# Attention orders, the split of x, the tile loads and the low halves of expert weights in a linear-attention and mixture-of-experts kernel

## The chip, the core and the metric

One core of a Trainium2 chip runs the whole program. Its engines are TensorE (PE, with its weight loads PEld), VectorE (DVE), ScalarE (ACT), GpSimd (POOL) and SyncE (SP), which here only issues DMAs. Each engine works through its own list of instructions in order and waits on semaphores. The metric is the device time of the program in microseconds, the median of several runs.

## What is computed

8 sequences of 512 tokens by 256 channels in fp32. First gated linear attention with 2 heads of 128 (cut from the reference):

```python
x = x + attn(layernorm(x))
#   q = silu(x @ Wq.T); f = sigmoid(x @ Wk.T); log_f = log_sigmoid(f); k = 1 - f; v = x @ Wv.T
#   S = exp(log_f_t)[:, None] * S + k_t[:, None] * v_t[None, :];  o_t = q_t @ S      (512 steps)
#   out = rmsnorm(o, norm_w) @ Wo.T
```

Then a mixture of 8 experts, of which each token takes 2:

```python
x = x + ffn(layernorm(x))
#   gate = xf @ gate_w; weights, sel = top_k(gate, k=2); weights = softmax(weights)
#   h = swiglu(dense_1_w @ xf + dense_1_b)       g * sigmoid(1.702 g) * (v + 1), g and v clipped at 9
#   y = dense_2_w @ h + dense_2_b;  out = sum of the 2 chosen y by their weights
```

## The kernel before

**Precision.** Activations and weights of the large products are split into a high and a low fp16 half; each product is the sum of high x high, high x low and low x high (`three`, line 377, and `up`, line 550).

**Attention stage.** The sequences go through a pipeline of five steps, one sequence per step and iteration: `t` statistics of x, `n` normalise, split and transpose x, `p` projections and scan, `m` outputs, norm, output projection and residual, `r` routing and dispatch of the rows. In iteration c these work on sequences a2 = c+3, a1 = c+2, a = c+1, b = c, z = c-1. On each engine `one(j, c)` gives the order of these steps by hand (lines 496, 624, 867, 1031). The decay scan runs over chunks of 64 and 128 tokens: VectorE scans the products of decays (L751), takes middle and end of each chunk (L753, L754), multiplies queries by decays (L771), and inverts the decays of each head (L775); GpSimd multiplies keys by them (L1049). Small steps of routing (`route_a` L814, `route_b` L831) are chains of short VectorE instructions, each waiting for the last. Layer norm is mean and variance (L727, L730), the inverse root on GpSimd (L1025 to L1029), and a subtract and multiply on VectorE (L739 for the first, L864 for the second). x is split in SBUF: high half by ScalarE (L671), low half by GpSimd (L1079); TensorE transposes both (L374), ScalarE copies them out (L621).

**Expert weights.** In each of the 8 m steps three chunks of 128x1024 fp32 arrive in `wst`; ScalarE multiplies one by 256 in place (L608), rounds it to fp16 (L610), and GpSimd subtracts for the low half (L1054). SyncE refills a buffer when its low half is done.

**Dispatch and plan.** GpSimd scatters each token's row (256 high and 256 low fp16 values, token number, two weights, expert number; 1040 bytes) twice into `dispatched_rows`, sorted by expert (L1043, 8 instructions a sequence). After the last one VectorE works out a plan of 39 tiles, 32 of 256 rows and 7 of 128.

**Tile stage.** For each tile SyncE loads its rows (L349, 4 buffers). TensorE transposes high and low halves (L546, 8 instructions, 4 in a half tile), one tile ahead; ScalarE copies them to `xT` (L701). `up` is 48 products (L559), ScalarE does silu and the linear part (L707, L709), VectorE clips, multiplies and splits (L993 to L1000), `down` of the tile before is 26 products (L569, L573), VectorE scales by the weight of the token (L1006), and GpSimd adds the rows into `out` by an indirect DMA (L1126, 2 instructions, 1 in a half tile). GpSimd copies token numbers and weights out of each row (L1109, L1110) and works out the weight (L1115 to L1121). SyncE loads tile i once the transposes and the copies of tile i-4 are done.

## Time and profile before

| | |
|---|---|
| median of 3 runs | 702.38 us (701.31 to 706.05) |
| profiled execution, its own time | 699.41 us |
| its span, first to last instruction | 697.6 us |
| PE / DVE / ACT / POOL busy | 568.8 / 460.9 / 325.4 / 445.5 us |
| mean granted clock of TensorE | 0.913 of full |
| chain of waits, share of the span | PE 52%, DVE 29%, issue 8%, POOL 5% |
| first load of a tile of rows issued | 345.94 us after the span's start |

The program has two stages. Up to about 342 us the sequences run through the attention; from 346 us the tiles. The chain of waits is the work that ended last, followed backwards: in the tiles it lies on PE's L559 (28% of the span) and L573 (14%), in the attention mostly on VectorE's lines. In a timeline row the first number is the start, the second the duration, and "x4" says how many instructions are merged. In a row of a window the five busy times are those of PE, PEld, DVE, ACT and POOL. The granted clock is 1.00 at 2.4 GHz and 0.50 at 1.2 GHz.

### The profile page before, as it was taken

The numbers are of one execution on the slowest core, as the hardware profiler recorded it, in microseconds if no ns is written. First come the engines' busy times: TensorE is split into PE (matmuls) and PEld (weight loads), VectorE is DVE, ScalarE is ACT, GpSimd is POOL, SyncE is SP. The second block draws the span as 40 slices with busy tenths as digits, with TensorE's granted clock in tenths as the row PEclk, the third lists the DMA queues.
The fourth block names the chain that finished last, engine by engine and source line by source line (L and its number), as shares of the span: only waits on it lengthen the run. The fifth ranks groups of instructions, "written<-read, shape, count | busy, mean of one in ns | idle before, by whom it ended". The sixth has DMA issues, their size and how long they took to land.

```text
span 697.6 us, 15603 instructions
## 1 busy us (share of the span) xinstructions
PE 568.8 (82%) x4647; PEld 467.7 (67%) x4648; DVE 460.9 (66%) x873; ACT 325.4 (47%) x589; POOL 445.5 (64%) x493
## 2 busy tenths in 40 slices
PE   1789878686868697773099999999999999999883
PEld 0368566665666676663078888888888888887662
DVE  6779999999999989845335555555555555545331
ACT  4355727373655646142065554444444444444431
POOL 3033848676767676758416677777777777776632
PEclk9988989797979888885589999999999999999998
DMA  8102323333332334333623333333343433333311
GB/s 246 62 1 61 122 91 114 130 110 125 113 113 92 114 99 115 100 86 118 201 76 46 58 60 60 57 59 61 61 61 61 61 61 50 64 48 47 47 17 23
DMA packets 43053, 57.33 MB, mean 82 GB/s; under 512 B 4226, under 2 KB 37506, under 8 KB 43010
## 3 DMA queue, kind: packets, MB, share of 16 engines
q1 hardware_dynamic: 29716, 38.96, 19.4%
q0 software_dynamic: 13296, 17.83, 15.4%
q8 instruction: 24, 0.39, 0.2%
q14 instruction: 17, 0.14, 0.1%
HBM read 32.10 MB, written 24.68 MB: 81 GB/s over the span
## 4 chain that ended last, share of the span: by engine, by line
PE 52%; DVE 29%; issue 8%; POOL 5%; DMA 2%; ACT 2%; SPq 0%; POOLq 0%; DVEq 0%; ACTq 0%
PE ps L559 28%; PE ps L573 14%; DVE ff L775 4%; DVE ff L751 3%; DVE chosen L824 3%; PE ps L546 2%; PE ps L569 2%; DVE xs L739 2%; POOL dispatched_rows L1043 2%; PE ps L382 2%; DVE sm L800 1%; DVE xn L864 1%; DVE st L727 1%; DVE xr L856 1%; DVE at L785 1%
## 5 line engine op out<-in xcount | busy, mean ns | idle before, releaser
L559 PE MATMUL ps<-xT,wes 128*128 128x256 f16 (+1 forms) x1872 | 203.3, 265 | 1.1 <-issue 0.9
L559 PEld LDWEIGHTS ps<-xT,wes 128*128 x1872 | 172.5, 98 | 24.9 <-issue 2.9
L1126 POOL DMA_INDIRECT out<-x2T,token x71 | 116.7, 1644 | 93.4 <-DVE x2T L1006 76.1
L1043 POOL DMA_INDIRECT dispatched_rows<-rows,dest x64 | 66.1, 1033 | 52.7 <-issue 30.3
L701 ACT ACTIVATE xT<-ps 128x1024 f16<-128x1024 f16 (+1 forms) x39 | 37.0, 948 | 121.1 <-PE ps L546 121.1
L993 DVE TENSOR_SCALAR ff<-ff 128x1024 f32<-128x1024 f32 (+1 forms) x20 | 12.9, 644 | 98.5 <-ACT ff L709 98.5
L993 DVE TENSOR_SCALAR at<-at 128x1024 f32<-128x1024 f32 (+1 forms) x19 | 12.9, 680 | 76.5 <-ACT at L709 76.5
L1054 POOL TENSOR_TENSOR wes<-wst,wes 128x1024 f16<-128x1024 f32 (+1 forms) x24 | 56.5, 2356 | 9.7 <-ACT wes L610 9.4
L573 PE MATMUL ps<-wes,ots 128*128 x432 | 53.4, 273 | 0.0
L707 ACT ACTIVATE kk<-ps,b1s 128x256 f32<-128x256 f32 (+1 forms) x80 | 36.3, 453 | 36.5 <-PE ps L559 34.5
L775 DVE RECIPROCAL ff<-ff 128x512 f32<-128x512 f32 x16 | 52.9, 3341 | 0.1
L573 PE MATMUL ps<-wes,xn 128*128 x420 | 51.9, 273 | 0.0
L1109 POOL COPY token<-rows 128x2 int32<-128x2 int32 (+1 forms) x39 | 46.2, 1185 | 6.2 <-DMA rows<-dispatched_rows 6.2
L707 ACT ACTIVATE qq<-ps,b1s 128x256 f32<-128x256 f32 (+1 forms) x76 | 34.8, 458 | 32.9 <-PE ps L559 32.9
L382 PE MATMUL ps<-xT,wp 128*128 128x512 f16 x192 | 46.3, 395 | 1.1 <-ACT xT L621 1.1
L461 PE MATMUL ps<-wos,ots 128*128 128x256 f32 x128 | 46.6, 543 | 0.0
L1110 POOL COPY meta<-rows 128x6 f32<-128x6 f32 (+1 forms) x39 | 45.4, 1165 | 0.0
L573 PEld LDWEIGHTS ps<-wes,ots 128*128 128x128 f16 x432 | 39.3, 98 | 8.4
L573 PEld LDWEIGHTS ps<-wes,xn 128*128 128x128 f16 x420 | 38.2, 98 | 8.2
L461 PEld LDWEIGHTS ps<-wos,ots 128*128 128x128 f32 x128 | 36.1, 289 | 7.8
L546 PE MATMUL ps<-chs,rows 128*128 128x128 f16 x284 | 23.1, 224 | 21.8 <-DMA rows<-dispatched_rows 21.8
L671 ACT ACTIVATE xhl<-xs 128x1024 f16<-128x1024 f32 x8 | 8.4, 1055 | 62.8 <-DVE xs L739 62.8
(155 smaller groups left out, 1200.7 us busy)
## 6 DMA issues: line engine op xcount, KB each, us to landing
wst<-we SPq DMA_DIRECT2D x24, 512.0 KB, 3.7
rows<-dispatched_rows SPq DMA_DIRECT2D x32, 260.0 KB, 2.7
xs<-x SPq DMA_DIRECT2D x8, 512.0 KB, 3.7
xr<-x SPq DMA_DIRECT2D x8, 512.0 KB, 3.6
out<-xr SPq DMA_DIRECT2D x8, 512.0 KB, 3.2
dispatched_rows<-pads SPq DMA_DIRECT2D x9, 260.0 KB, 3.2
out<-x2T,token POOLq DMA_INDIRECT x71, 3.9
dispatched_rows<-rows,dest POOLq DMA_INDIRECT x64, 3.0
```

The source lines that it names most:

```text
L382: mm = pe.matmul(o, lhs(a, k), rhs(c, k), start=n == 0, stop=n == len(terms) - 1)
L461: mm = pe.matmul(bank(c // 2)[:, c % 2 * D:(c % 2 + 1) * D], ots[:, h, chunk(c)], wos[:, h, :], start=h == 0, stop=h == NH - 1)
L546: mm = pe.transpose(bank16(4 + i.par)[:, (2 * part + k) * i.rows + s * P:(2 * part + k) * i.rows + (s + 1) * P], row_buffer(rows, i)[:, s, ...
L559: mm = pe.matmul(bank(j)[:, g * RT:g * RT + i.rows], lhs, xTm(i)[:, 2 * c + k, :], start=n == 0, stop=n == len(terms) - 1)
L573: mm = pe.matmul(o, hhl(i)[:, a, j, s * P:(s + 1) * P], rhs, start=False, stop=j == FJ - 1 and (a, c) == (0, 1))
L707: act.activation(silu_of(i)[:, q, :], bank(q)[:, 0:i.rows], ACT.Silu, bias=b1s[:, bass.ds(e * 2 * FJ + q, 1)], scale=ALPHA / (SX * SW)).th ...
L775: dve.reciprocal(f, f).then_inc(S["re_done"], 1)
L1043: pool.indirect_dma_start(rows_dram, bass.IndirectOffsetOnAxis(ap=dest[:, z.par, i, c_:c_ + 1], axis=0), rows_i[:, z.par, c_, :], None).th ...
L1054: pool.tensor_tensor(wes[:, 1, bass.ds(m * WCH, WCH)], wst[:, slot], wes[:, 0, bass.ds(m * WCH, WCH)], ALU.subtract).then_inc(S["we_low"], 1)
L1109: pool.tensor_copy(token[:, i.slot, 0:i.parts], row_buffer(rows_i, i)[:, :, D]).then_inc(S["meta_ready"], 1)
L1110: pool.tensor_copy(m, row_buffer(rows32, i)[:, :, D + 1:D + 4]).then_inc(S["meta_ready"], 1)
L1126: pool.indirect_dma_start(out, bass.IndirectOffsetOnAxis(ap=token[:, z.slot, s:s + 1], axis=0), y_of(z)[:, s], None, compute_op=ALU.add).t ...
```

## The change

- **Orders.** `one` is reordered on each engine. On VectorE the states (`states`) come first and are those of b, not of a; the scan comes before `route_a`, which now stands behind both reciprocals. On TensorE `states` follows the K projection, V stands ahead of the output projection, keys and scores alternate by head. On ScalarE the two key sigmoids stand behind the decays.
- **x split from PSUM.** TensorE transposes the normalised fp32 x (8 instructions for 16). ScalarE rounds the transposed x in PSUM to the high half, VectorE subtracts it from PSUM for the low half (`low_half`).
- **Normalisation** of both layer norms moves to ScalarE with scale and bias by row; GpSimd works out the bias in two more small instructions a norm.
- **Scan.** The first decay of each chunk goes straight to `resets` by a ScalarE instruction, so the copy and memset go; the copies L753 and L754 go.
- **Routing.** The cast of the chosen experts (L824) goes; two comparisons read the indices directly.
- **Expert weights.** ScalarE scales and rounds in one pass; the low half moves from GpSimd to VectorE as one scalar_tensor_tensor (`low_weights`).
- **Tile loads.** SyncE loads the rows by a DMA that transposes on its way (`dma_start_transpose`), straight into the layout that `up` reads, and token, weights and expert by a second DMA of 16 bytes a row. L546, L701, L1109 and L1110 go. The load of tile i now waits until the scatter of tile i-4 has landed (`added`) and `up` of tile i-4 is done.

Cut to its core, in the order SyncE, TensorE, ScalarE, VectorE, GpSimd:

```diff
-            return t[:, i.slot // 2, i.slot % 2 * SR:i.slot % 2 * SR + i.parts]
+        def starts(t):
+            return t[:].rearrange("p (g t) -> p g t", t=HALF)[:, :, 0]
+        def rest(t):
+            return t[:].rearrange("p (g t) -> p g t", t=HALF)[:, :, 1:HALF]
         def xTm(i):
-            return flat(xT)[:, i.par * 4 * RT:i.par * 4 * RT + 4 * i.rows].rearrange("p (q t) -> p q t", t=i.rows)
+            return flat(rows)[:, i.slot * 4 * RT:i.slot * 4 * RT + 4 * i.rows].rearrange("p (q t) -> p q t", t=i.rows)
+        def meta(i, dt):
+            return flat(xT).bitcast(dt)[:, i.slot * SR * 4:i.slot * SR * 4 + i.parts * 4].rearrange("p (s w) -> p s w", w=4)
...
-                    wait_apart(sp, ("xl_ready", b.upto(1, 2)),
+                    wait_apart(sp, ("t1_done", b.upto(1, 2)),
                                    ("ss_done", b.upto(1)))
...
-                wait_apart(sp, ("tx_done", i.upto(1, -3)),
-                               ("meta_ready", i.upto(2, -6)))
+                wait_apart(sp, ("g1_done", i.upto(FJ, -3 * FJ)),
+                               ("added", i.upto_parts(16, 4)))
                 row = sp.value_load(roff[0:1, bass.ds(i.n, 1)], min_val=0, max_val=SPARE)
-                sp.dma_start(row_buffer(rows_i, i), rows_dram[bass.ds(row, i.rows), :].rearrange("(s p) n -> p s n", p=P)).then_inc(xg_in[i.slot], 16)
+                sp.dma_start_transpose(xTm(i), rows16_dram[bass.ds(row, i.rows), 0:2 * D]).then_inc(xg_in[i.slot], 16)
+                sp.dma_start(meta(i, I32), rows_dram[bass.ds(row, i.rows), D:D + 4].rearrange("(s p) n -> p s n", p=P)).then_inc(xm_in[i.slot], 16)
...
-                        mm = pe.transpose(bank16(part)[:, k * L + c * P:k * L + (c + 1) * P],
-                                          xhl[:, part, c, k * P:(k + 1) * P], identh)
+                        mm = pe.transpose(bank(k)[:, chunk(c)], xs[:, b.par, c, k * P:(k + 1) * P], ident)
...
-                        wait(pe, "sig_k", b.upto(2 * NH, 2 * h + 2))
+                        wait(pe, "sig_k", b.upto(2 * NH, NH + h + 1))
...
             def one(j, c):
                 t, n, p, m, r = stages(c)
                 a2, a1, a, b, z = (Seq(j, c + 3 - q) for q in range(5))
-                last = m and not p
                 if p:
                     project_heads(a, 1, "kp_done")
+                if m:
+                    states(b)
                 if r:
                     transposed_x2(z, last=not p)
                 if p:
                     project_heads(a, 0, "qp_done")
-                if r and p:
+                if m:
+                    outputs(b)
+                if r:
                     gates(z, last=not m)
                 if m:
-                    outputs(b)
-                if r and not p:
-                    gates(z, last=not m)
-                if r and not last:
-                    ranks(z)
-                if m:
                     squares(b)
-                    mixed(b, last=not p)
-                if r and last:
-                    ranks(z)
                 if p:
                     project_v(a)
+                if m:
+                    mixed(b, last=not p)
+                if r:
+                    ranks(z)
+                if n:
+                    transposed_x(a1)
                 if p:
-                    scores(a)
-                    keys(a)
-                if n:
-                    transposed_x(a1, 0)
-                    transposed_x(a1, 1)
-                if p:
-                    states(a)
+                    for h in range(NH):
+                        keys(a, h)
+                        scores(a, h)
...
-            def tile_transposed(i):
...
             def up(i, e):
-                pe.wait_ge(S["xtc_ready"], i.upto(1))
+                pe.wait_ge(xg_in[i.slot], i.turn * 16 + 16)
...
-            def split_weights(b, q, slot):
+            def high_weights(b, q, slot):
                 m = b.n * CPS + q
                 act.wait_ge(st_in[slot], (CPS * b.j + (CPS * b.c + q) // 2) * 16 + 16)
-                act.activation(wst[:, slot], wst[:, slot], ACT.Copy, scale=SW).then_inc(S["we_scaled"], 1)
-                act.wait_ge(S["we_scaled"], m + 1)
-                act.activation(wes[:, 0, bass.ds(m * WCH, WCH)], wst[:, slot], ACT.Copy).then_inc(S["we_high"], 1)
...
-                wait(act, "t1_done", a.upto(2, part + 1))
+                act.activation(wes[:, 0, bass.ds(m * WCH, WCH)], wst[:, slot], ACT.Copy, scale=SW).then_inc(S["we_high"], 1)
+            def normalise1(a):
+                act.wait_ge(S["rstd1"], a.upto(2))
+                for c in range(C):
+                    act.activation(xs[:, a.par, c], xs[:, a.par, c], ACT.Identity, bias=sh1[:, c:c + 1], scale=rs1[:, c:c + 1])\
+                        .then_inc(S["xn_ready"], 1)
...
+            def high_half(a):
+                act.wait_ge(S["t1_done"], a.upto(1))
                 wait(act, "vp_done", a.upto(2, 0))
-                act.activation(xT[:, part], bank16(part).rearrange("p (k t) -> p k t", t=L), ACT.Copy)\
-                    .then_inc(S["xT_ready"], 1)
+                act.activation(xT[:, 0], ps[:, 0:KD, :], ACT.Copy).then_inc(S["xT_ready"], 1)
...
-                        wait(act, "kt_done", a.upto(NH, 0))
+                    act.wait_ge(S["sig_k"], a.upto(2 * NH, NH))
+                    act.activation(starts(resets), starts(ff), ACT.Sigmoid).then_inc(S["dec_ready"], 1)
+                    act.activation(rest(dd), rest(ff), ACT.Sigmoid).then_inc(S["dec_ready"], 1)
+                    wait(act, "a_done", a.upto(NH, 0))
+                    wait(act, "kt_done", a.upto(NH, 0))
+                    for h in range(NH):
                         act.activation(kk[:, h], bank(2 + h), ACT.Sigmoid, scale=-1 / (SX * SW)).then_inc(S["sig_k"], 1)
-                if p:
-                    act.wait_ge(S["sig_k"], a.upto(2 * NH))
-                    act.activation(ff[:], ff[:], ACT.Sigmoid).then_inc(S["dec_ready"], 1)
...
+                    high_weights(b, 0, slot(0))
+                    high_weights(b, 1, slot(1))
+                if r:
+                    wait(act, disp[z.par], z.half * (2 * C * 16))
+                    act.activation(rows[:, z.par, :, 0:D], xn2[:], ACT.Copy).then_inc(S["rowhi_ready"], 1)
+                if n:
+                    normalise1(a1)
                 if r:
                     act.wait_ge(S["route_a"], z.upto(ROUTE_A))
                     for i, sign in enumerate((1, -1)):
...
+                if n:
+                    high_half(a1)
+                if m:
+                    high_weights(b, 2, slot(2))
...
+                if m:
+                    normalise2(b)
...
+            def scan(a):
+                dve.wait_ge(S["dec_ready"], a.upto(2))
+                dve.tensor_tensor_scan(ff[:], dd[:], resets[:], 0.0, ALU.mult, ALU.add).then_inc(S["scan_done"], 1)
...
-                dve.tensor_copy(dmid[:], d[:, :, 0, HALF - 1]).then_inc(S["mid_done"], 1)
-                dve.tensor_copy(dend[:], d[:, :, 1, HALF - 1]).then_inc(S["mid_done"], 1)
-                dve.wait_ge(S["mid_done"], a.upto(3, 2))
-                dve.reciprocal(rmid[:], dmid[:]).then_inc(S["rmid_done"], 1)
-                dv, mv = dend[:].rearrange("p (h c) -> p h c", c=C), dmid[:].rearrange("p (h c) -> p h c", c=C)
-                dve.tensor_tensor(gg[:], dv[:, :, 0:C - 1], mv[:, :, 1:C], ALU.mult).then_inc(S["mid_done"], 1)
+                dve.reciprocal(rmid[:], d[:, :, 0, HALF - 1]).then_inc(S["rmid_done"], 1)
...
+            def low_half(a):
+                dve.wait_ge(S["xT_ready"], a.upto(2, 1))
+                dve.tensor_tensor(xT[:, 1], ps[:, 0:KD, :], xT[:, 0], ALU.subtract).then_inc(S["xT_ready"], 1)
...
-                step(dve.tensor_copy(chosen[:].rearrange("p i c -> p c i"), lidx[:, :, 0:2]))
-                experts = const("eidx").unsqueeze(1).unsqueeze(1).broadcast_to((P, 2, C, E))
-                step(dve.tensor_tensor(onehot[:], experts, chosen[:].unsqueeze(3).broadcast_to((P, 2, C, E)), ALU.is_equal))
+                experts = const("eidx").unsqueeze(1).broadcast_to((P, C, E))
+                for i in range(2):
+                    step(dve.tensor_tensor(onehot[:, i], experts, lidx[:, :, i:i + 1].broadcast_to((P, C, E)), ALU.is_equal), hold=i == 1)
...
+            def low_weights(b, q):
+                m, slot = b.n * CPS + q, (CPS * b.c + q) % 2
+                dve.wait_ge(S["we_high"], m + 1)
+                dve.scalar_tensor_tensor(out=wes[:, 1, bass.ds(m * WCH, WCH)], in0=wst[:, slot], scalar=SW,
+                                         in1=wes[:, 0, bass.ds(m * WCH, WCH)], op0=ALU.mult, op1=ALU.subtract).then_inc(S["we_low"], 1)
...
-                last = m and not p
+                if m:
+                    states(b)
                 if p:
-                    decays(a)
-                if r:
-                    route_a(z)
-                if p:
+                    scan(a)
                     queries(a)
-                if r and not last:
-                    route_b(z)
-                if p:
-                    dve.wait_ge(S["qt_ready"], a.upto(1))
+                    middles(a)
+                    scaled_queries(a)
                     inverse_decays(a, 0)
                 if m:
                     dve.wait_ge(S["ss_done"], b.upto(1))
                     dve.tensor_scalar(ssv[:], bank(4)[:, 0:C], 1 / D, EPS_RMS, ALU.mult, ALU.add).then_inc(S["ssv_ready"], 1)
                 if p:
                     inverse_decays(a, 1)
+                if m:
+                    low_weights(b, 0)
+                if r:
+                    route_a(z)
+                if m:
+                    residual(b)
+                    dve.wait_ge(S["x2_ready"], b.upto(C))
+                    wait(dve, "rstd2", b.upto(2, 0))
+                    row_stats(b, xr, st2, mv2, "ln2_stats", "ln2_mv")
+                if r:
+                    route_b(z)
+                if m:
+                    low_weights(b, 1)
                 if n:
-                    normalise1(a1)
-                if m:
-                    residual(b)
+                    low_half(a1)
                 if p:
                     masks(a)
                 if m:
-                    dve.wait_ge(S["x2_ready"], b.upto(C))
-                    row_stats(b, xr, st2, mv2, "ln2_stats", "ln2_mv")
+                    low_weights(b, 2)
                 if t:
                     stats1(a2)
-                if r and last:
-                    route_b(z)
-                if m:
-                    normalise2(b)
-                if p:
-                    states(a)
...
+                if m:
+                    root_mean_square()
+                if r:
+                    low_rows()
+                if p:
+                    divided_keys(0)
+                    divided_keys(1)
+                if m:
+                    rstd(b, mv2, "ln2_var", rs2, sh2, "rstd2", "ln2_mv", "xn2_ready")
+                if r:
                     wait_apart(pool, ("route_b", z.upto(ROUTE_B)), ("rowlo_ready", z.upto(1)), ("tok_ready", z.upto(1)))
                     dispatch(0)
                     dispatch(1)
...
+                    rstd(a2, mv1, "ln1_var", rs1, sh1, "rstd1", "ln1_mv", "xn_ready")
                 if r:
                     dispatch(3)
...
-                    wait_apart(pool, (xg_in[i.slot], i.turn * 16 + 16),
-                                     ("added", i.upto_parts(16, 4)))
-                    m = meta[:, i.slot, 0:i.parts]
-                    pool.tensor_copy(token[:, i.slot, 0:i.parts], row_buffer(rows_i, i)[:, :, D]).then_inc(S["meta_ready"], 1)
-                    pool.tensor_copy(m, row_buffer(rows32, i)[:, :, D + 1:D + 4]).then_inc(S["meta_ready"], 1)
-                    pool.wait_ge(S["meta_ready"], i.upto(2))
```

VectorE, one iteration of the attention loop, from the first reciprocal of sequence a, with the waits. Before:

```order
L775 RECIPROCAL ff<-ff 128x512 [waits qt_ready]
L884 TENSOR_SCALAR ssv<-ps 128x4 [waits ss_done]
L775 RECIPROCAL ff<-ff 128x512
L737 REGISTER_ALU
L739 TENSOR_SCALAR xs<-xs,mv,rs 128x256 [waits rstd1]
L739 TENSOR_SCALAR xs<-xs,mv,rs 128x256 x3
L852 ISA [waits rms_ready]
L855 ISA [waits xr_in]
L856 SCALAR_TENSOR_TENSOR xr<-ps,rms,xr 128x256 [waits y_done]
```

After the change (ff, wes, lmax are the decays, the expert weights, the top gate values):

```order
L757 RECIPROCAL ff<-ff 128x512 [waits qt_ready]
L860 TENSOR_SCALAR ssv<-ps 128x4 [waits ss_done]
L757 RECIPROCAL ff<-ff 128x512 [waits qt_ready]
L834 ISA
L835 ISA [waits we_high]
L835 SCALAR_TENSOR_TENSOR wes<-wst,wes 128x1024
L802 MAX lmax<-ps 128x8 [waits lg_done]
L802 MAX lmax<-ps 128x8 x3
L248 ISA
L805 MAX_INDEX lidx<-lmax,ps 128x8 [waits route_a]
L805 MAX_INDEX lidx<-lmax,ps 128x8 x3
```

The four normalising instructions and the residual stood behind the reciprocals; now a low half of weights and `route_a`, which used to stand ahead of the queries, do.

TensorE in the tile stage, from the end of `down` of one tile to the start of `up` of the next, with the waits. Before:

```order
L569 MATMUL ps<-b2s,ones 128x256
L573 MATMUL ps<-wes,ots 128x256 x12
L546 MATMUL ps<-chs,rows 128x128 [waits xtc_ready,xg_in3]
L546 MATMUL ps<-chs,rows 128x128 x7
L581 TENSOR_LOAD etab
L581 ISA x2
L559 ISA [waits sv_ready,xtc_ready]
L559 MATMUL ps<-xT,wes 128x256 x2
```

After the change:

```order
L560 MATMUL ps<-b2s,ones 128x256
L564 MATMUL ps<-wes,ots 128x256 x12
L570 TENSOR_LOAD etab
L570 ISA x2
L550 ISA [waits sv_ready,xg_in2]
L550 MATMUL ps<-rows,wes 128x256 x2
L550 ISA
L550 MATMUL ps<-rows,wes 128x256
L550 ISA
```

The eight transposes between `down` and `up` are gone, and `up` waits for the load itself (xg_in2) in place of ScalarE's copy (xtc_ready).

## Rows read from the trace of the kernel before

**Rows 1.** The page, part 1: busy time, share of the span, instructions.

```profile
PE 568.8 (82%) x4647; PEld 467.7 (67%) x4648; DVE 460.9 (66%) x873; ACT 325.4 (47%) x589; POOL 445.5 (64%) x493
```

**Rows 2.** Windows: PE, PEld, DVE, ACT, POOL busy, clock, DMA, GB/s.

```profile
175.00:212.00 37.00, 28.79 (x196) 23.64 (x194) 35.58 (x76) 19.55 (x29) 26.64 (x24) 0.86 0.36 115
420.00:620.00 200.00, 200.00 (x1841) 168.24 (x1840) 105.08 (x137) 98.20 (x201) 151.60 (x180) 1.00 0.38 59
```

**Rows 3.** Timeline: three of the eight products of queries and decays.

```profile
30.49 1.22 DVE L771 TENSOR_TENSOR qt<-qq,ff 128x1024 f32<-128x1024 f32 x1
...
91.14 1.22 DVE L771 TENSOR_TENSOR qt<-qq,ff 128x1024 f32<-128x1024 f32 x1
...
275.61 1.23 DVE L771 TENSOR_TENSOR qt<-qq,ff 128x1024 f32<-128x1024 f32 x1
```

**Rows 4.** Timeline of one sequence: VectorE steps that go, one of GpSimd.

```profile
211.85 3.46 DVE L739 TENSOR_SCALAR xs<-xs,mv,rs 128x256 f32<-128x256 f32 x4
...
223.10 1.38 DVE L864 TENSOR_SCALAR xn<-xr,mv,rs 128x256 f32<-128x256 f32 x4 [0.21 <-POOL rs L1029]
...
229.38 1.92 DVE L753 COPY dmid<-ff 128x8 f32<-128x8 f32 x1
...
233.37 4.71 DVE L824 CAST chosen<-lidx 128x8 f32<-128x8 uint32 x1
...
235.92 2.12 POOL L1054 TENSOR_TENSOR wes<-wst,wes 128x1024 f16<-128x1024 f32 x1
```

**Rows 5.** Groups and timeline: the nearest rows to what is added.

```profile
L1000 DVE TENSOR_TENSOR ots<-xs,ots 128x1024 f16<-128x1024 f32 (+1 forms) x20 | 22.4, 1119 | 0.7
...
215.22 1.65 DVE L856 SCALAR_TENSOR_TENSOR xr<-ps,rms,xr 128x256 f32<-128x256 f32 x4
...
L707 ACT ACTIVATE kk<-ps,b1s 128x256 f32<-128x256 f32 (+1 forms) x80 | 36.3, 453 | 36.5 <-PE ps L559 34.5 <-DVE xn L1000 1.8
...
L775 DVE RECIPROCAL ff<-ff 128x512 f32<-128x512 f32 x16 | 52.9, 3341 | 0.1
```

**Rows 6.** Windows and timeline: the clock, one product at either level.

```profile
238.00:239.00 1.00, 0.30 (x11) 0.31 (x12) 0.93 (x5) 0.33 (x3) 0.04 (x1) 0.50 0.00 0
248.00:249.00 1.00, 1.00 (x6) 0.75 (x6) 1.00 (x2) 0.00 (x0) 1.00 (x2) 0.93 0.37 133
...
242.51 6.48 PE L461 MATMUL ps<-wos,ots 128*128 128x256 f32 x16
...
307.64 3.70 PE L461 MATMUL ps<-wos,ots 128*128 128x256 f32 x16
```

**Rows 7.** The chain of waits in one full tile: start, duration, what.

```profile
501.53 5.24 PE ps L559 x48
...
510.03 0.45 PE ps L546 x8
```

**Rows 8.** The chain of waits between two half tiles.

```profile
663.18 0.22 PE ps L546 x4
663.40 0.24 issue
```

**Rows 9.** The page, parts 3 and 6, and the timeline: loads and scatters.

```profile
q1 hardware_dynamic: 29716, 38.96, 19.4%
...
rows<-dispatched_rows SPq DMA_DIRECT2D x32, 260.0 KB, 2.7
...
out<-x2T,token POOLq DMA_INDIRECT x71, 3.9
...
511.74 0.87 DVE L1006 TENSOR_SCALAR x2T<-ps,wrow 128x256 f32<-128x256 f32 x2
...
515.53 1.97 POOL L1126 DMA_INDIRECT out<-x2T,token  x1 [0.30 <-issue]
```

**Rows 10.** The timeline: the first load of a tile, its first product.

```profile
345.94 6.64 SPq L349 DMA_DIRECT2D rows<-dispatched_rows  x6
...
351.41 6.64 PE L559 MATMUL ps<-xT,wes 128*128 128x256 f16 x48
```

253 lines of the change are left out of this document (92 added, 161 removed).

## The prediction

> **What bounds the kernel now.** I read the page first. TensorE is busy 82% of the span and VectorE 66% [rows 1], but these are means over two stages with different limits, so the windows come next [rows 2]. In 37 us of the attention VectorE is busy 35.6, TensorE 28.8, GpSimd 26.6, ScalarE 19.6: VectorE is the bound. In 200 us of full tiles TensorE is busy all the time, VectorE half of it. So a saving in the attention counts if it is VectorE's, one in the tiles if it is TensorE's.
>
> The pace of the attention is the distance between the products L771, one a sequence [rows 3]: from the third to the eighth 275.61 - 91.14 = 184.5 us, or 36.9 a gap; the first two gaps, 30.49 to 91.14, take 60.7. The timeline shows what VectorE does in a gap [rows 4]. The cast of 8 numbers per partition (L824) takes 4.71 us; it ends as GpSimd's subtraction for the weights (L1054, 235.92 to 238.04) ends, and the copy L753 of as few takes 1.92. So these are waits for GpSimd, not work. While the cast stands TensorE has nothing, and its granted clock falls to 0.50 (1.2 GHz), back at 2.4 GHz only ten us later: the same 16 products of L461 take 6.48 us at the low level and 3.70 at the high one [rows 6].
>
> In the tiles the chain of waits is all TensorE [rows 7]: 48 products from 501.53, the transposes of the next tile from 510.03 for 0.45, together 8.95 a tile.
>
> **The attention.** Out of VectorE's gap go L739 3.46, L864 1.38, L753 1.92 and L824 4.71 [rows 4], 11.5 us. In come three subtractions of weights of 128x1024: nearest is L1000, also 1024 elements with fp16 out, 1.12 each [rows 5], 3.4 together; one low half of x out of PSUM, between that 1.12 and the 1.65 of four quarters of as many elements from PSUM (L856) [rows 5], taken at 1.3; and a second small comparison, about 0.2, an estimate from the short steps of the trace. Net 11.5 - 4.9 = 6.6, so 36.9 becomes 30.3. Nothing else reaches that. TensorE's 28.8 per gap [rows 2] hold the stretch at half speed; ten us of them at 1.2 GHz could be five at 2.4, and without the stall of the cast it has no reason to fall: some 24. ScalarE loses three scaling passes and two full ones over x, and gains eight quarter passes of about 0.45 (L707, [rows 5]): 19.6 stays about 20. GpSimd loses three subtractions of 2.12 and that of x, 8.5 us, and gains two short steps a norm: about 19. Its other steps still block short VectorE copies now and then, and a first-of-its-kind order waits somewhere; I add 0.7 and take **31.0 a gap** (ends: 29.5, the sum with no stall, and 34.5, where half of the gain goes into new waits).
>
> I walked one iteration through the new order, engine by engine; the covers hold, with little room in two places. The K projection of the next sequence needs `low_half`, which stands behind the low weights and `route_b`; behind K come the states, and VectorE's next iteration begins with them. VectorE has the masks, a low half of weights and the statistics of x in between, which I estimate at under 1 us more than K and the states take on TensorE. The query sigmoids now follow the key sigmoids; by my estimate they land within 1 us of the end of VectorE's scan. The transposes of x are now fp32 but half as many. The refill of the weight buffers waits for VectorE's low half in place of GpSimd's; no chunk is wanted sooner than it lands. Past the third product five gaps follow, the last without statistics of x (1.8 less): 4 x 31.0 + 29.2 = 153.2 for 184.5, **-31.3**.
>
> The start: setup steps of VectorE now stand behind the split of the first sequence, so its scan waits for them, +1.4. The first gap is a chain through the two reciprocals of 3.34 [rows 5] and loses about 2; the second has norms and weights but no routing and loses about 5.8. Together **-6.4** (from -12 to 0). The end, from the eighth product (275.61) to the first load of a tile (345.94) [rows 3, 10], is 70.3: with few sequences left, TensorE waits longer between its steps and runs at the low clock, and GpSimd's 8 scatters of the sixth sequence now stand ahead of the low rows of the seventh. Against that the cast and a normalisation go. I take **-1.3** (from -6 to +4).
>
> **The tiles.** The transposes go from the bound: 32 x 0.45 [rows 7] = 14.4. In a half tile 0.22 of transposes and 0.24 of issue behind them stand in the chain [rows 8]: 7 x 0.46 = 3.2. Together **-17.6**, if the load is there in time. ScalarE's copy out and GpSimd's two copies had slack. From the first load to the first product 5.47 us pass now [rows 10], of which the landing is 2.7 [rows 9], the rest transposes, copy and their waits; with a landing of 3.5 it is 4.0, **-1.5**.
>
> Now the new wait. Take T as the start of a tile's first product and p as the time of a tile. The `up` two tiles on begins at 510.48 [rows 7]; the products of `down` are scaled by 512.61, 2.1 later, the second scatter is issued at 515.53, 5.0 later, and has landed 3.9 after that [rows 9]: T + 2p + 8.9. Then SyncE needs about 1 us for the row number and the issue, and the load takes L; the tile four later starts at T + 4p. So p can't be below (9.9 + L) / 2. With p = 8.5 nothing is lost up to L = 7.1. Behind the waiting load on SyncE stand only the small second load and the next tile's; who waits for them is TensorE.
>
> No row shows a transposing load. Below, L is bounded by the plain load of the same bytes from the same queue, 2.7. Above, if the pieces were of 32 bytes (my assumption), 8,192 of them at this queue's mean time a packet, 19.4% x 16 x 697.6 / 29,716 = 73 ns over 16 engines [rows 9], it is 37 us. I take 3.5, by the row of the same bytes, rows and queue. The page "VectorE: DVE Perf Modes" of the Trainium skill, section "The three transpose paths", gives 1309 ns for 128x128 in bf16 through the DMA; a tile of 256 rows is eight of those, and one after the other they would take 10.5 us, which no row here shows. By that p would be 10.2 and the tiles' term 32 x 1.25 - 3.2 = +37 in place of -17.6, a total of 698.
>
> **The sum.** -31.3 - 6.4 - 1.3 - 17.6 - 1.5 = -58.1 from the profiled execution's 699.4 is 641.3. The median of the runs, 702.4, lies 3.0 above that execution, so **644**.
>
> **Rivals.** First, *the attention gains half*: the new order waits at K or at the queries, or TensorE waits long enough before K to fall to the low clock. Against it stands the slack above; for it, how little it is. 34.5 a gap is 5 x 3.5 = 17.5 more: 662, range 655 to 675. Second, *the transposing load is late but not ruinous*, L from 7.1 to 10.7: each us above 7.1 costs 0.5 a full tile, 16 us in all, up to the whole gain, 645 to 702. Third, on the other side, *the transposing load takes over 10.7 us*: the chain up, down, scatter, load, up then sets the pace, and that load has replaced a transpose of 0.45 us. At L = 14, p = 11.95, 3.45 more for each of 32 tiles: 644 + 110 = 754. It decides from p = 10.3, where 32 x 1.8 eats the gain of 58, L = 10.7. For it: scattering each row over 128 partitions is far more pieces than a plain load has, and the scatter of tile i-4 is now in the chain. Against it: the bytes are 30 GB/s, where the attention moves 115 [rows 2], and 16 engines share them. The Trainium skill's figure above lies just short of the point of no gain. That the transposing load is instead a plain one can't be; fourth, *all covers hold*, 29.5 a gap and a short start: below 622.
>
> **Chances.** Forecast (622 to 655) 0.58; first rival 0.19; second 0.08, of which 0.03 end within 1%; third 0.11; fourth 0.04. A measurement of this kernel can tell about 1% from no change. Faster by more than 1%: 0.58 + 0.19 + 0.05 + 0.04 = 0.86; within 1% 0.03; slower 0.11. The range 622 to 672 leaves out the third, most of the second and the fourth, 0.19.
>
> **What would show it.** Gaps of L771's successor of about 31 us, with no cast over 1 us in them and the clock at 1.00 through the output projection: the attention term. A tile period near 8.5 us, TensorE busy throughout, and a landing of the transposing load under 7.1: the tile term. A first load near 307 us: all of the stage ahead of it. The prediction is wrong if TensorE waits in each tile for the DMA, or if VectorE sits idle at the states or queries for more than 2 us a gap.

## The result, and the profile after

The changed kernel takes 655.36 us (median of four runs, 652.86 to 656.38), the kernel before 703.0 (701.31 to 706.05): a ratio of 0.931, 95% interval 0.927 to 0.936. The forecast was 644, with a range of 622 to 672. Two later series of the same kernel on other occasions gave 651.25 and 655.44. The profiled execution took 654.47 and its span is 652.6; against the span of 697.6 before, that is 45.0 less, where the sum had 58.1. The first load of a tile is issued at 317.06, where the prediction named 307.

The page of after, part 1, for [rows 1]:

```profile
PE 542.7 (83%) x4299; PEld 443.5 (68%) x4300; DVE 430.1 (66%) x809; ACT 280.9 (43%) x582; POOL 395.8 (61%) x415
```

Two windows with the columns of [rows 2], one gap of the attention from product to product, and 200 us of tiles:

```profile
182.66:213.74 31.08, 26.28 (x190) 22.13 (x189) 29.75 (x67) 18.53 (x34) 22.58 (x23) 0.89 0.43 136
420.00:620.00 200.00, 196.25 (x1771) 162.15 (x1768) 109.96 (x147) 77.19 (x192) 146.58 (x148) 1.00 0.44 61
```

VectorE is still the bound of the attention (29.75 of 31.08), TensorE that of the tiles (full tiles keep it busy without a break; the 3.75 us missing from 200 lie in the half tiles after 592). The product of queries and decays, L771 before, is L752 now. Its third to fifth and its last start in the timeline, for [rows 3]:

```profile
84.43 1.23 DVE L752 TENSOR_TENSOR qt<-qq,ff 128x1024 f32<-128x1024 f32 x1
115.86 1.23 DVE L752 TENSOR_TENSOR qt<-qq,ff 128x1024 f32<-128x1024 f32 x1
151.40 1.23 DVE L752 TENSOR_TENSOR qt<-qq,ff 128x1024 f32<-128x1024 f32 x1
...
243.41 1.23 DVE L752 TENSOR_TENSOR qt<-qq,ff 128x1024 f32<-128x1024 f32 x1
```

The five gaps are 31.4, 35.5, 31.3, 31.1 and 29.7, 159.0 together for a forecast of 153.2. One of them is 4.2 longer than its neighbours. The timeline of that gap, VectorE and then GpSimd, shows why:

```profile
120.41 3.34 DVE L757 RECIPROCAL ff<-ff 128x512 f32<-128x512 f32 x1
123.67 6.14 DVE L835 SCALAR_TENSOR_TENSOR wes<-wst,wes 128x1024 f32 x1
129.73 0.38 DVE L802 MAX8 lmax<-ps 128x8 f32<-128x8 f32 x4
...
123.01 1.06 POOL L1030 TENSOR_TENSOR rms<-ssv,cfs 128x4 f32<-128x4 f32 x1
124.04 2.12 POOL L1034 TENSOR_TENSOR rows<-xn,rows 128x1024 f16<-128x1024 f32 x1
126.10 0.19 POOL L1036 COPY rows<-cfs 128x4 int32 x1
126.25 2.47 POOL L1026 TENSOR_TENSOR kk<-kk,ff 128x512 f32<-128x512 f32 x2
```

The subtraction for the low weights, L835, takes 1.16 to 1.23 elsewhere. Here it starts at 123.67, while GpSimd computes, and ends 1.1 us after GpSimd's run does (128.72). The gaps that look well have the same in small, in both directions:

```profile
190.46 1.16 DVE L835 SCALAR_TENSOR_TENSOR wes<-wst,wes 128x1024 f32 x1
192.77 1.38 DVE L808 TENSOR_TENSOR onehot<-cfs,lidx 128x32 f32<-128x32 f32 x2
...
188.41 2.12 POOL L1034 TENSOR_TENSOR rows<-xn,rows 128x1024 f16<-128x1024 f32 x1
190.48 1.18 POOL L1036 COPY rows<-cfs 128x4 int32 x1
191.63 2.47 POOL L1026 TENSOR_TENSOR kk<-kk,ff 128x512 f32<-128x512 f32 x2
```

GpSimd's copy of four numbers, L1036, takes 1.18 and ends with VectorE's L835, where it took 0.19 above. The two comparisons L808 (0.30 when alone) take 1.38 and end with GpSimd's products L1026 at 194.1.

The tiles, for [rows 7]: no transposes, and TensorE's `up` starts every 8.49 us with no wait ahead of it. The load of a tile is one transposing transfer; SyncE's row is its issue. The last two rows are the first load and its product, for [rows 10].

```profile
498.46 5.40 PE L550 MATMUL ps<-rows,wes 128*128 128x256 f16 x48
506.95 5.40 PE L550 MATMUL ps<-rows,wes 128*128 128x256 f16 x48
...
500.23 1.25 SPq L353 DMA_TRANSPOSE rows<-dispatched_rows  x1
...
317.06 1.35 SPq L353 DMA_TRANSPOSE rows<-dispatched_rows  x1
320.42 4.88 PE L550 MATMUL ps<-rows,wes 128*128 128x256 f16 x22 [19.47 <-DMA rows<-dispatched_rows]
```

The DMA view of 400 to 560 us has the queue's packets, MB and share of the 16 engines, and the median from issue to landing, for [rows 9]:

```profile
q1 hardware_dynamic: 25097, 5.03, 16.9%
...
rows<-dispatched_rows SPq DMA_TRANSPOSE x19, 3.1
```

### The profile page after: what moved, and what is told of

Read it like the earlier page. It is cut to its first block, busy times and chain, and to the rows that moved or that the text cites. A ratio compares the mean times of both kernels' runs of the same rounds, so it can differ in the third digit from the quotient of the medians.

```text
span 652.6 us, 14709 instructions
## 1 busy us (share of the span) xinstructions
PE 542.7 (83%) x4299; PEld 443.5 (68%) x4300; DVE 430.1 (66%) x809; ACT 280.9 (43%) x582; POOL 395.8 (61%) x415
## 4 chain that ended last, share of the span: by engine, by line
PE 55%; DVE 28%; issue 6%; DMA 4%; ACT 3%; SPq 2%; POOL 1%; DVEq 0%; POOLq 0%; ACTq 0%
PE ps L550 29%; PE ps L564 14%; DVE ff L757 6%; PE ps L386 3%; DVE wes L835 3%; DVE st L712 2%; PE ps L560 2%; DVE onehot L808 2%; DVE ff L725 2%; DVE xr L844 2%; DVE qt L752 1%; DMA out<-x2T,xT 1%; DVE qq L746 1%; PE ps L379 1%; DMA qt<-wqkv 1%
## 5 line engine op out<-in xcount | busy, mean ns | idle before, releaser
L550 PE MATMUL ps<-rows,wes 128*128 128x256 f16 (+1 forms) x1872 | 203.3, 266 | 21.0 <-DMA rows<-dispatched_rows 19.7
L550 PEld LDWEIGHTS ps<-rows,wes 128*128 x1872 | 174.3, 98 | 45.6 <-issue 22.8
L1082 POOL DMA_INDIRECT out<-x2T,xT x71 | 114.9, 1618 | 91.5 <-DVE x2T L985 72.3
L1071 POOL TENSOR_TENSOR wrow<-xT,pt 128x2 f32<-128x2 f32 (+1 forms) x39 | 56.4, 1447 | 9.7 <-DMA xT<-dispatched_rows 9.7
L386 PEld LDWEIGHTS ps<-xT,wp 128*128 128x128 f16 x192 | 18.7, 103 | 34.8 <-issue 9.1
L696 ACT ACTIVATE ff<-ps,b1s 128x256 f32<-128x256 f32 (+1 forms) x80 | 35.7, 446 | 0.0
L1075 POOL TENSOR_TENSOR wrow<-wrow,xT 128x2 f32<-128x2 f32 (+1 forms) x39 | 33.6, 861 | 3.3
L696 ACT ACTIVATE at<-ps,b1s 128x256 f32<-128x256 f32 (+1 forms) x76 | 34.2, 450 | 0.0
L835 DVE SCALAR_TENSOR_TENSOR wes<-wst,wes 128x1024 f16<-128x1024 f32 (+1 forms) x24 | 33.8, 1411 | 0.6
L985 DVE TENSOR_SCALAR x2T<-ps,wrow 128x256 f32<-128x256 f32 x71 | 31.2, 477 | 2.2 <-PE ps L564 1.5
```

Source lines behind the costliest of these rows:

```text
L386: mm = pe.matmul(o, lhs(a, k), rhs(c, k), start=n == 0, stop=n == len(terms) - 1)
L550: mm = pe.matmul(bank(j)[:, g * RT:g * RT + i.rows], lhs, xTm(i)[:, 2 * c + k, :], start=n == 0, stop=n == len(terms) - 1)
L696: act.activation(value_of(i)[:, q, :], bank(q)[:, RT:RT + i.rows], ACT.Identity, bias=b1s[:, bass.ds(e * 2 * FJ + (FJ + q), 1)], scale=SH ...
L835: dve.scalar_tensor_tensor(out=wes[:, 1, bass.ds(m * WCH, WCH)], in0=wst[:, slot], scalar=SW, in1=wes[:, 0, bass.ds(m * WCH, WCH)], op0=AL ...
L985: dve.tensor_scalar(y_of(z)[:, s], bank(6 + z.par)[:, s * D:(s + 1) * D], wrow[:, z.slot, 1, s:s + 1], None, ALU.mult).then_inc(S["y_ready ...
L1071: pool.tensor_tensor(same, m[:, :, 3], ef, ALU.subtract).then_inc(S["w_ready"], 1)
```

## Experiments on the tiles

**The tile stage alone.** The kernel before with the change's tile stage and nothing else of it.

```diff
-    sp.dma_start(row_buffer(rows_i, i), rows_dram[bass.ds(row, i.rows), :]...)
+    sp.dma_start_transpose(xTm(i), rows16_dram[bass.ds(row, i.rows), 0:2 * D])...
+    sp.dma_start(meta(i, I32), rows_dram[bass.ds(row, i.rows), D:D + 4]...)
     # and no tile_transposed on TensorE, no copy out on ScalarE
```

> The kernel before with only the tile stage of the change: the transposing row loads and the 16 bytes a row beside them, no transposes on TensorE, no copy out on ScalarE; the attention is the old one. The theory that the two parts of the change add up: 32 x 0.45 + 7 x 0.46 + 1.5 = 19.1 less, so 703.0 - 19.1 = 684 (680 to 688), tile period 8.5, attention gaps unchanged at about 36.9. The rival, that the load starts late for the tile stage only after the new attention: another tile period than the 8.49 seen after the change.

Measured 685.96 against 703.94 beside it, 18.0 less, ratio 0.974 (0.971 to 0.976). The tile period is 8.49, and the five gaps of the attention are 184.4 us for 184.5. From the first load of a tile (350.17) to the end of the span pass 335.2 us; in the changed kernel it is 335.5, in the one before 351.7. So the new tile stage is worth the same behind either attention, 16.1 to 16.4 us in the traces and 18.0 in the medians; the rest of the 48, some 30, is the attention's, by subtraction: the new attention was not run with the old tile stage.

**The chain behind the load.** Each load waits for the scatter of one tile later.

```diff
-    ("added", i.upto_parts(16, 4))
+    ("added", i.upto_parts(16, 3))
```

> The changed kernel, in which a tile's load waits for the scatter of one tile later (the tile three before it in place of four). By the prediction's chain (up, down, scatter, load, up) the time of a tile can then not be below 9.9 + L, with L = 3.2 as the trace after shows 13.1 us, 4.6 more for each of 32 full tiles: 655 + 147 = 802, some more for the half tiles (800 to 830). If 13.1 comes out, the 9.9 is right and the free landing time of 7.1 us with it. The rival, that the scatter is not in the chain or lands sooner: under 11 us a tile, under 740.

Measured 765.52 in a single execution, a miss: 11.97 us a tile (381.68 to 573.26 for 16 tiles), not 13.1. TensorE waits in every second tile:

```profile
491.42 7.08 PE L550 MATMUL ps<-rows,wes 128*128 128x256 f16 x48 [5.12 <-DMA rows<-dispatched_rows]
...
501.59 5.40 PE L550 MATMUL ps<-rows,wes 128*128 128x256 f16 x48
515.28 7.08 PE L550 MATMUL ps<-rows,wes 128*128 128x256 f16 x48 [5.03 <-DMA rows<-dispatched_rows]
```

The scatter of a tile does not hang on the `up` two tiles on, as the prediction had it, but on the end of its own `down`, which TensorE reaches before it waits. With w for one `up` and one `down` (8.5 at the high clock, 10.2 with a slow `up` as at 491.42) the chain is w + 9.9 + L for two tiles here: 10.2 + 9.9 + 3.2 = 23.3, measured 23.9. In the changed kernel it has three tiles of time: 3p is at least 8.5 + 9.9 + L. That gives the same 7.1 us of free landing, but a us above costs a third of a us a tile, not half.

**More loads a tile.** Five, then three transposing loads per tile, all but one into buffers that nobody reads; TensorE waits for all.

```diff
+    for q in range(4):        # second kernel: range(2)
+        sp.dma_start_transpose(spare(i, q), rows16_dram[bass.ds(row, i.rows), 0:2 * D]).then_inc(xg_in[i.slot], 16)
-    pe.wait_ge(xg_in[i.slot], i.turn * 16 + 16)
+    pe.wait_ge(xg_in[i.slot], (i.turn * 16 + 16) * 5)        # * 3
```

> The changed kernel, in which each tile's rows are loaded by five transposing loads in place of one (four of them into buffers that nobody reads) and TensorE waits for all five. The prediction says that a landing time is free up to 7.1 us and costs half of what is above. If the five go out one behind the other at the 1.25 us that one takes to issue, the last lands 3.2 + 4 x 1.25 = 8.2 after the first is issued, a tile takes 9.05 and the total is 655 + 32 x 0.56 = 673 (665 to 680). Rival one, that they share the DMA engines and finish together inside 7.1: 655 to 658. Rival two, that each waits for the one before, 5 x 3.2 = 16: 13 us a tile, about 800.

> The changed kernel with three transposing loads a tile in place of one, TensorE waiting for all three. Five took 10.0 us from the first issue to the last landing, since issues got longer (1.25 to 1.84) and landings too (4.2). Three should take 2.7 of issue and 3.5 of landing, 6.2, under the 7.1 that the prediction called free: a tile stays at 8.5 and the total within 3 us of the changed kernel. The rival, that the free time is less than 7.1: with L = 6.2 and the chain 1 us longer than read, 3p = 18.4 + 1 + 6.2 gives 8.53, no more than 2 us; only a chain 3 us longer shows, 3p = 27.6, 9.2 a tile and 22 us in all.

Both missed: 739.3 (1.050 of before, 1.046 to 1.053) and 684.46 (0.970, 0.965 to 0.974). With five loads, the DMA view of 400 to 560 us (a queue's packets, MB and share of 16 engines; then the median landing of the scatters):

```profile
q1 hardware_dynamic: 84893, 20.14, 79.6%
...
out<-x2T,xT POOLq DMA_INDIRECT x30, 5.1
```

With three, the timeline of one tile's loads and of the `up` that waits for them:

```profile
483.51 1.25 SPq L356 DMA_TRANSPOSE rows<-dispatched_rows  x1
484.80 1.30 SPq L358 DMA_TRANSPOSE qt<-dispatched_rows  x1
486.14 1.31 SPq L358 DMA_TRANSPOSE vv<-dispatched_rows  x1
...
491.25 5.41 PE L555 MATMUL ps<-rows,wes 128*128 128x256 f16 x48 [0.28 <-DMA vv<-dispatched_rows]
```

The second takes 29.0 more than the changed kernel beside it. With three loads L, from the first issue to the last landing, is 7.7 and not 6.2, and the scatter lands in 4.9 instead of 3.9: 3p = 8.5 + 10.9 + 7.7 = 27.1 gives 9.0 a tile; measured 9.18 (381.20 to 573.88 for 21 tiles). With five, 79.6% of the 16 engines' time in 10.7 us a tile is 1.7 us of all 16 for each load; L is 10.0, the scatter 5.1, and 3p = 29.6 gives 9.9; measured 10.7, some of it TensorE's low clock (a tile of 7.08). So the three-tile form of the chain holds, and several transposing loads slow each other and the scatters. In the changed kernel, with one load a tile, 16.9% of 160 us for 19 loads is 1.4 us of all 16 engines for each, its small second load included (11.7% and 18 loads, or 1.0, for the plain ones before). That the engines' time is what they share fits these shares; no run tries it by itself. In the changed kernel the load issued at 500.23 has landed 3.5 us before its `up`.

## Experiments on the attention

**Without the cast.** The kernel before, its comparison reading the indices themselves.

```diff
-    step(dve.tensor_copy(chosen[:]..., lidx[:, :, 0:2]))
-    step(dve.tensor_tensor(onehot[:], experts, chosen[:]..., ALU.is_equal))
+    for i in range(2):
+        step(dve.tensor_tensor(onehot[:, i], experts, lidx[:, :, i:i + 1]..., ALU.is_equal), hold=i == 1)
```

> The kernel before without the cast of the chosen experts (L824): the comparison with the expert numbers reads the indices themselves, in two halves, as in the change; all else is old. Theory A, that VectorE and GpSimd exclude each other for every VectorE operation that reads or writes SBUF on all its operands, so that whatever stands there waits until GpSimd's run of subtractions ends: the comparisons take over the 4.71 us of the cast, the time stays within 3 us of 703. Theory B, as in the prediction, that it is the cast of few numbers that waits: some 4.5 us go from each of six or seven gaps, 672 to 680.

699.16 against 703.94, ratio 0.994 (0.992 to 0.996): 4.8 less, far from theory B and somewhat more than the 3 that theory A allowed. The five gaps of its trace are 183.8 us for 184.5, so most of the 4.8 is not in them; where it comes from is not shown. The comparisons took over the wait of the cast [rows 4], in four sequences 4.20 to 4.83 for two of them:

```profile
158.97 4.20 DVE L825 TENSOR_TENSOR onehot<-cfs,lidx 128x32 f32<-128x32 f32 x2
...
195.32 4.71 DVE L825 TENSOR_TENSOR onehot<-cfs,lidx 128x32 f32<-128x32 f32 x2
...
232.01 4.83 DVE L825 TENSOR_TENSOR onehot<-cfs,lidx 128x32 f32<-128x32 f32 x2
```

So it is not the cast that waits, but what stands there while GpSimd has subtractions in a row. In the changed kernel those subtractions of 2.12 have left GpSimd; the next experiment puts them back.

**The weights' low halves back on GpSimd**, in the changed kernel, with ScalarE's scaling pass.

```diff
-    dve.scalar_tensor_tensor(out=wes[:, 1, ...], in0=wst[:, slot], scalar=SW, in1=wes[:, 0, ...], ...)
+    act.activation(wst[:, slot], wst[:, slot], ACT.Copy, scale=SW)
+    pool.tensor_tensor(wes[:, 1, ...], wst[:, slot], wes[:, 0, ...], ALU.subtract)
```

> The changed kernel with one part undone: ScalarE scales each chunk of weights in place and then copies its high half, and GpSimd subtracts (2.12 a chunk), two chunks behind the products for the keys and one behind the first norm. Theory A, that VectorE waits out GpSimd's runs: VectorE loses 3 x 1.2 = 3.6 of work a gap, GpSimd grows from about 24 to 30 of 31 us, and the waits of comparisons and of small steps behind the longer runs take back what is saved and more: 655 to 670. Theory B, that only VectorE's own work counts: gaps of 31.3 - 3.6 = 27.7, 655 - 7 x 3.6 = 630 (627 to 635).

670.64, where the changed kernel beside it takes 651.25: 19.4 more, though VectorE has 3.6 us less to do a gap: theory A, just over its 670. The gaps are 33 to 35 us, and the small steps of `route_b` show it (lines of that kernel); GpSimd's two subtractions run from 203.52 to 207.72:

```profile
203.93 1.75 DVE L825 CAST dest<-place 128x8 int32<-128x8 f32 x1
205.59 0.16 DVE L828 CAST rows<-lidx 128x4 f32<-128x4 uint32 x1
205.66 2.09 DVE L829 TENSOR_SCALAR rows<-wsig 128x4 f32<-128x4 f32 x1
...
203.52 4.20 POOL L1021 TENSOR_TENSOR wes<-wst,wes 128x1024 f32 x2
```

The five gaps are 170.8 us for 159.7 beside it. VectorE has 18.0 less work in them, but is busy only 3.7 less (147.9 for 151.5), so its steps waited 14.3 more inside their own durations. It also stood idle 14.8 longer, nearly all in waits for TensorE's states (8.2 for 1.3) and output projection (5.5 for 0) and for ScalarE's query sigmoids (2.3 for 0). The first half is the exclusion itself. Whether the second half is its delay passed on, or also ScalarE's added pass, no run separates.

**The low half of x twice.** Is all of VectorE's time worth its length?

```diff
+    dve.tensor_tensor(xT[:, 1], ps[:, 0:KD, :], xT[:, 0], ALU.subtract).then_inc(S["twice"], 1)
+    dve.wait_ge(S["twice"], a.upto(1))
     dve.tensor_tensor(xT[:, 1], ps[:, 0:KD, :], xT[:, 0], ALU.subtract).then_inc(S["xT_ready"], 1)
```

> The changed kernel with the low half of x (L741, 1.22 on VectorE) computed twice, once a sequence more. If VectorE's work sets the pace of all attention gaps, 8 x 1.25 = 10 more, 665 (663 to 667). The rival, that some gaps have slack on VectorE or are paced by GpSimd or TensorE: under 3 us more, 655 to 658.

665.0 against 651.25, 13.8 more for 10 of work. The eighth product starts 10.1 later (253.82 for 243.75), the rest comes behind it. That the sum fits is in part luck: gap by gap the step costs from -0.4 (the gap of the long L835) to +4.3 (the last), not 1.25 each. In the last gap VectorE then stands 3.63 us idle for the states of TensorE, which wait behind the K projection, which waits for this step: the slack that the prediction had named as small is real and small.

**The two engines side by side.** A kernel that holds none of the layer, only the pairs.

```diff
+    tests = [reciprocal, copy, scaling, statistics, tensor_tensor (f32 and fp16 out), scan,
+             tensor_tensor and scaling out of PSUM, and copy, sum, cast, reciprocal of 8 numbers]
+    # VectorE: each test once beside four GpSimd operations in a row, then once alone
```

> Not the layer: it copies x to the output and leaves all of the computation out. For 13 operations of VectorE it issues each once while GpSimd is in a row of four subtractions of 128x1024 out of SBUF (about 8.5 us), once while GpSimd is in a row of four one-operand scalings, and each once more with GpSimd idle. Theory A: an operation whose operands all lie in SBUF, two of them or one in a copy, a cast or a scaling, waits for the end of GpSimd's row (6 us and more in place of its own time), even with 8 numbers a partition; a reciprocal, statistics and operations that read PSUM do not. Theory B: the operations only share bandwidth, so that the large ones get slower in part (up to twice) and the small ones hardly. The scan with two SBUF operands should wait by A, since GpSimd's steps waited for it in the trace after.

Beside GpSimd's subtractions and then alone, in the timeline:

```profile
6.97 6.55 DVE L120 RECIPROCAL vc<-va 128x1024 f32<-128x1024 f32 x1 [2.84 <-POOL gh L177]
...
110.38 3.35 DVE L124 TENSOR_TENSOR vc<-va,vb 128x1024 f32<-128x1024 f32 x1 [2.89 <-POOL gh L177]
118.33 1.23 DVE L124 TENSOR_TENSOR vc<-va,vb 128x1024 f32<-128x1024 f32 x1 [4.60 <-POOL gh L177]
...
188.78 1.22 DVE L127 TENSOR_TENSOR vc<-ps,vb 128x1024 f32<-128x1024 f32 x1 [2.89 <-POOL gh L177]
...
236.61 2.29 DVE L129 COPY vt<-vs 128x8 f32<-128x8 f32 x1 [2.89 <-POOL gh L177]
243.57 0.17 DVE L129 COPY vt<-vs 128x8 f32<-128x8 f32 x1 [4.67 <-POOL gh L177]
...
302.02 0.20 DVE L132 RECIPROCAL vt<-vs 128x8 f32<-128x8 f32 x1 [2.89 <-POOL gh L177]
```

Which operations wait is theory A's list: copy, cast, scaling, sum and scan with all operands in SBUF take 2.12 us longer, whatever their size; reciprocals, statistics and the two that read PSUM take what they take alone. How long they wait is not A's: 2.12 us, the rest of one GpSimd operation of 2.34, not the row of four. Beside GpSimd's one-operand scalings they wait 0.82 only. The Trainium skill, page "SBUF — State Buffer", section "Who interferes with whom", has a list that fits: a VectorE copy, cast or scaling in a two-port mode and any GpSimd instruction, or a VectorE instruction with two SBUF inputs and a GpSimd one that reads SBUF, exclude each other for a whole instruction. The trace agrees beside the subtractions (2.12 of 2.34); beside the scalings, of 2.76 each, the wait of 0.82 is shorter than an instruction, and the measurement decides. In the layer the wait went over several of GpSimd's instructions (four of them from 123.67), which this run doesn't reproduce. Why VectorE isn't let in between them there stays open.

**Edits of order.** First one wait more on GpSimd; then two further edits. The changed kernel ran beside each.

```diff
     if p:
+        if r: wait_apart(pool, ("route_a", z.upto(ROUTE_A)))
         divided_keys(0)
         divided_keys(1)
...
     # and in the second kernel also
+        if m and not p: low_rows(b)        # GpSimd: after four of the eight scatters of the sequence before
+    if m and not p: dve.wait_ge(S["rstd2"], b.upto(2))        # VectorE: ahead of low_weights(b, 1)
```

> The changed kernel itself, as the base for the three runs beside it on the same chip: 655 (652 to 658) by its earlier runs.

> The changed kernel with one more wait on GpSimd: in an iteration that routes, its two products for the keys (L1026, 2.48 together) wait until VectorE has done route_a. Theory, that VectorE's comparison L808, which takes 1.4 to 1.5 in place of 0.30 in five iterations, stands behind those two products, and that VectorE is the bound: 5 x 1.15 = 5.7 less, and in the iteration where the low weights took 6.14 the run of GpSimd before which they wait ends 2.5 sooner: 655.4 - 8 = 647 (646 to 651). Rival, that the keys are then late for TensorE's transposes, or that another operation of VectorE waits in the same way where L808 did: no change, 654 to 657.

> The changed kernel itself, as the base for the run beside it on the same chip: 653 (650 to 657) by its earlier runs.

> The changed kernel with three edits of order, no work added or taken: the products for the keys wait for route_a (as in the run with that edit alone, 2.8 less in time and 4.9 less at the first load of a tile); GpSimd's low rows of the last sequence come after four of the eight scatters of the sequence before it, not behind all (the comparison L808, 2.89 at 297.17, then takes 0.30: 2.6 less); the last two low halves of weights on VectorE wait for the last norm's factors, which stood behind them (L1008 0.87 and L1010 1.08 in place of about 0.2 each: 1.5 less). Theory, that each is on the path: 2.8 + 2.6 + 1.5 = 7 less than the run beside it, 646, with the first load of a tile near 308.5. The rival, that TensorE's low clock or another wait takes the place of these, as it took 3.3 of the first: 2 to 4 less.

The first gives 648.46 beside 651.25 (ratios to before 0.924, 0.920 to 0.927, and 0.928, 0.924 to 0.931), the three together 644.9 beside 655.44 (0.916, 0.913 to 0.919, and 0.930, 0.928 to 0.932): 10.5 less, where the theory had 7, and the fastest kernel of this case. With the first edit L808 takes 0.29 in each of its six gaps, the long L835 2.23 for 6.16, and the five gaps are 151.2 us for 159.7. That is the 8 us forecast, but the time falls by 2.8 only: 648.46 lies in the forecast's range because the kernel beside it was faster than the 655.4 it started from. The first load of a tile comes 4.6 earlier: from the eighth product to it 76.9 us pass for 73.6. Windows of that stretch, of the kernel as changed and with the wait:

```profile
263.70:273.70 10.00, 8.16 (x58) 7.92 (x58) 3.77 (x8) 3.97 (x9) 7.87 (x8) 0.83 0.69 239
```

```profile
255.80:265.80 10.00, 8.91 (x41) 8.51 (x42) 3.74 (x7) 3.03 (x6) 7.87 (x8) 0.52 0.67 239
```

The seventh sequence's states and outputs now fall into a granted clock of 0.52, not 0.83, so 41 matrix products take what 58 did; the products of the stretch behind it are slower too (L454 3.05 for 1.93). With all three edits the comparison in the tail takes 0.29 for 2.92, and the first load stands at 306.50 for 319.02. Of these 12.5 us, 2.0 are there at the first product already (31.15 for 33.14), ahead of every edit, so the excess over the forecast of 7 is not shown to be the edits'.

## Why the prediction was right, and where it was off

Against the sum, all from the profiled execution of after:

- **Five gaps**: -25.5 for -31.3. Four of the five came out at 31.4, 31.3, 31.1 and 29.7 for 31.0 and 29.2. The step that failed is the 0.7 for new waits: the second comparison was 1.1 more by its wait for GpSimd in four of the gaps, and one L835 of 6.14 cost 5. From [rows 4] I had taken that short copies wait for GpSimd; that two-input operations such as the new L808 and L835 do too is what the step lacked, and the kernel without the cast shows it. What was taken out held in total, not term by term, as the lines below show.
- **The clock**: the projection L465 runs at the high level (3.62 at 187.61 for 16 products, as the 3.70 of [rows 6]), but the low level did not go, it moved behind it: 0.50 from 194 to 198, after TensorE had stood from 191.2 to 194.5 for `route_a` (second lines below). Said "1.00 through the output projection": right, the 16 products take 3.62 in four of the five gaps and 3.80 in the last; that TensorE would fall to 24 busy: it has 26.3 there and 27.3 on the mean.
- **The start**: -6.7 for -6.4 (third product at 84.43 for 84.7), its parts less well: first product +2.5 for +1.4, then -4.0 for -2 and -5.2 for -5.8.
- **The end**: +3.3 for -1.3. The scatters ahead of the low rows were seen, their price was not: the comparison L808 takes 2.89 from 297.17, as the low rows (L1034) run until 300.0. And the last norm's factors take 3.8 us on GpSimd (283.82 to 287.60) for 1.7 before, for two more steps and for L835 beside them (L1010 1.08 for 0.23). The last edits took both waits out.
- **Full tiles**: 8.49 for 8.94 a tile, as said; landing 3.1 for 3.5. From the first tile's start to that of the first half tile it is 271.5 for 283.6, -12.2 for -14.4: the first two tiles took 0.8 longer (16.66 for 15.86), as more of their products ran at the low clock (granted 0.50 from 320 to 324 and 0.70 from 324 to 328). Before, it was 0.50 from 348 to 352, where most of the time went by ahead of them in transposes, and 0.76 from 352 to 356.
- **Half tiles**: from the first one's start to the last one's -1.8 for -3.2, nearly all of it in the first two. The later four start 6.9 to 7.2 us apart before and after: the transposes of 0.22 went, but not the issue time ahead of `up` (0.25 to 0.46 for 0.12 to 0.24), and what asks for it was not tried. From the first product to the last scatter it is -14.1 for -17.6.
- **First load to product**: 3.4, -2.1 for -1.5.
- **The median over the profiled execution**: the 3.0 added for it were 0.9 in the changed kernel.
- **The rival of the slow load** (0.11) falls: the load lands in 3.1, less than the 10.5 of eight transposes in a row. Its price a us was mis-sized (half for a third), its threshold of 7.1 not.

The kernel before, groups of VectorE from the third product to the eighth (91.14 to 275.61 us), then its timeline:

```profile
L824 DVE CAST chosen<-lidx 128x8 f32<-128x8 uint32 x5 | 18.2, 3633 | 0.2
L753 DVE COPY dmid<-ff 128x8 f32<-128x8 f32 x5 | 7.9, 1572 | 0.2
...
152.84 4.82 DVE L751 TENSOR_TENSOR_SCAN ff<-ff,resets 128x1024 f32<-128x1024 f32 x1
...
261.63 2.69 DVE L800 TENSOR_TENSOR sm<-smt,gg 128x256 f32<-128x256 f32 x1
...
270.00 2.00 DVE L759 TENSOR_TENSOR gg<-dend,dmid 128x6 f32<-128x6 f32 x1
```

The sum took the 4.71 and 1.92 of one sequence for all five. Over the five gaps the cast and the copy are 7.1 us less than that. But three other steps waited in their place (2.29, 0.42 and 0.12 in the other gaps), 6.7 together, and these waits went too. Also, 1.8 was taken off for the last gap from a mean that has such a gap in it, and 2.1 of small copies and a memset (L747, L749, L754) were left out of what goes. These errors cancel, which is luck; that the waits move from step to step and keep their sum is the same thing that the kernel without the cast shows.

The kernel after, for the clock, a window and TensorE's first step in it:

```profile
194.00:198.00 4.00, 2.37 (x23) 2.29 (x24) 3.77 (x16) 1.27 (x4) 0.10 (x1) 0.50 0.76 281
...
194.51 0.43 PE L496 MATMUL ps<-msel,chs 128*128 128x8 f16 x10 [3.29 <-DVE msel L810]
```

The misses are 5.8 + 4.6 + 3.5 - 0.3 - 0.6 = 13.0, which makes 641.3 into 654.3 for the 654.47 measured. The two large ones of the attention are mostly waits that the sum had at nothing or too low; that of the tiles is the low clock at their start and issue time.

## What to carry to other kernels

When a short step of one engine takes microseconds in a trace, find who ends when it ends, and list the operand places (SBUF or PSUM, one or two) of both: a change that only swaps the short step keeps the wait, and one that shortens or moves the other engine's run removes it. Before work is moved from GpSimd to VectorE or back, see which of its new neighbours read SBUF twice; a wait that lets GpSimd start behind VectorE's small steps gave 1.1 us a sequence here, though TensorE's clock took part of it back. A saving in a chain that repeats is worth its length only while TensorE's clock and the next engine's queue stay as they were.

## Not expected of the hardware

A transposing load of 256 rows of 512 fp16 numbers from DRAM takes 1.25 us of SyncE, lands in 3.1 and occupies about 1.4 us of all 16 DMA engines, 1.7 with three or five at once, which slow each other and the scatters beside them (3.8 to 4.9 and 5.1). GpSimd's small steps wait for VectorE as VectorE's do for it (L1036 1.18 for 0.19). In the tile stage GpSimd's first step for a tile's weights (L1071) takes 1447 ns on the mean; the one of 505.05 ends at 506.89 as VectorE's L974 ends at 506.86. It is off the path: GpSimd then stands idle 1.44 for VectorE's scaled rows before its next scatter.
